# Half of the expert lookups beside the second layer's attention, and a recurrence with streamed weights

## What was changed

The lookup of tiles 0 to 31 (the first half of every sequence) stays in layer 0, half a tile in each round. For tiles 32 to 63 layer 0 writes the row, the query, the indices and the probabilities of each token to memory, and layer 1 does the lookup, two tiles for each sequence, beside the attention of the sequences before. The up halves are multiplied in place by ScalarE and added by TensorE with the identity as the stationary operand; the fourth group takes that way too. In the recurrence the states are now the stationary operand (16 columns) and the weights are streamed (384 columns); each thread writes its own 32 partitions of a bank, input gates and biases are added into the same bank step by step, and the new state is turned back by a transposition and a copy. In layer 1 the three score banks become one for each of the two attentions, the eighth bank takes the up sums, and some buffers are shared.

```diff
+EARLY = TILES // 2
+FFN_FROM = 3
+LAST = FFN_FROM + 2 * EARLY
+LATE = CH - EARLY * STEPS // P        # 2 tiles of each sequence in layer 1
+AHEAD = 3
+FFN_AT = -2
+GATHER_LEAD = 6
...
 # layer 0, GpSimd
-            def gather(t, par):
-                wait_apart(pool, (weights_in, LOADS), (idx_ready, t + 1))
-                for g in range(GROUPS):
+            def gather(m, mp, half):
+                wait_apart(pool, (weights_in, LOADS), (fm_in, 16 * (m + 1)))
+                for g in range(2 * half, 2 * half + 2):
...
 # layer 0, TensorE
+            def gate_inputs(t, s, par):
+                if s == 0:
+                    pe.wait_ge(x_t_ready, t + 1)
+                g = G[s % 2]
+                for k in range(K):
+                    pe.matmul(g[k * QUAD:(k + 1) * QUAD, :], bias_rows[:, k, :], gate_bias[:, :],
+                              start=True, stop=False, skip_group_check=True)
+                for k in range(K):
+                    pe.matmul(g[k * QUAD:(k + 1) * QUAD, P:GW], x_t[par][:, s * B:s * B + QUAD],
+                              w_ih[:, k * GATES * P:(k + 1) * GATES * P], start=False, stop=False, skip_group_check=True)
             def gru_step(n, s, par):
                 if at_least(n, 1) or s:
                     pe.wait_ge(h_ready, STEPS * n + s)
-                for out, g in ((nr_bank[:, 0:KB], 2), (nr_bank[:, KB:2 * KB], 0), (z_bank[:, 0:KB], 1)):
-                    for k in range(K):
-                        c = (k * GATES + g) * P
-                        m = pe.matmul(out[:, k * B:(k + 1) * B], w_hh[:, c:c + P], prev[:, k, :],
-                                      start=(k == 0 and g != 0), stop=True, skip_group_check=True)
+                for k in range(K):
+                    prev = h_t[par][:, k, s - 1, :] if s else h_t[1 - par][:, k, STEPS - 1, :]
+                    m = pe.matmul(G[s % 2][k * QUAD:k * QUAD + B, 0:GATES * P], prev,
+                                  w_hh[:, k * GATES * P:(k + 1) * GATES * P], start=False, stop=True, skip_group_check=True)
+                m.then_inc(gates_ready, 1)
+                if s < STEPS - 1:
+                    gate_inputs(n, s + 1, par)
+            def gru_turn(n, s):
+                pe.wait_ge(h_rows_ready, STEPS * n + s + 1)
+                pe.transpose(G[s % 2][:, 0:P], h_rows[:, :], ident[:, :]).then_inc(h_turned, 1)
...
+                for j in range(GS):
+                    x = pe.matmul(S[0][:, 0:P], ident[:, :], rows[:, g * GS + j, P:2 * P], ...)
 # layer 0, ScalarE
+                nc.scalar.activation(rz[:, :], G[s % 2][:, P:3 * P], ACT.Tanh, scale=0.5).then_inc(rz_tanh, 1)
...
+            def gru_keep(n, s, par):
+                act.wait_ge(h_turned, STEPS * n + s + 1)
+                nc.scalar.copy(h_t[par][:, :, s, :], G[s % 2][:, 0:P]...[:, :, 0:B]).then_inc(h_ready, 1)
+            def scale_up(m, g, js):
+                act.wait_ge(val_ready, GROUPS * m + g + 1)
+                for j in js:
+                    row = rows[:, g * GS + j, P:2 * P]
+                    nc.scalar.activation(row, row, ACT.Copy, scale=val[:, g * GS + j:g * GS + j + 1]).then_inc(up_scaled, 1)
 # layer 0, VectorE: five operations for a recurrence step instead of eight
+                V.scalar_tensor_tensor(np1[:, :], rz[:, 0:P], 1.0, g[:, 0:P], ALU.add, ALU.mult)
+                V.tensor_tensor(np2[:, :], np1[:, :], g[:, 3 * P:GW], ALU.add).then_inc(n_pre, 1)
+                V.scalar_tensor_tensor(h_a[:, :], rz[:, P:2 * P], 1.0, h_rows[:, :], ALU.add, ALU.mult)
+                dve.wait_ge(n_tanh, t)
+                V.scalar_tensor_tensor(h_b[:, :], rz[:, P:2 * P], 1.0, nn[:, :], ALU.subtract, ALU.mult)
+                V.scalar_tensor_tensor(h_rows[:, :], h_a[:, :], 0.5, h_b[:, :], ALU.mult, ALU.subtract).then_inc(h_rows_ready, 1)
...
-            def add_last_up(n, par):
...
 # layer 1
-        SC = [bank(f"SC{i}") for i in range(3)]
+        SA, SF = bank("SA"), bank("SF")
+        U = bank("U")
...
+            for b in range(-AHEAD, 2):
+                one(b, b % 2)
...
+            def gather(y, i):                      # GpSimd, four slots a unit
+                ...
+                    for j in range(g * GS + 4 * i, g * GS + 4 * i + 4):
+                        pool.indirect_dma_start(out=rows[:, j, :], ...).then_inc(rows_in[g], 16)
...
-                before = bank_before(s, 2 * u)
-                if before:
-                    pe.wait_ge(*before)
+                wait(pe, a_exp, UNITS * s + u)
...
-                pe.wait_ge(*bank_before(s + 1 + (u + F_LAG) // UNITS, 2 * t + 1))
+                wait(pe, f_exp, UNITS * s + u)
...
+            def down(y, i):                        # VectorE, four slots a unit
+                ...
+                    for j in range(g * GS + 4 * i, g * GS + 4 * i + 4):
+                        row = rows[:, j, 0:P]
+                        own.mark(V.tensor_tensor_reduce(row, row, fm[:, q, 0:P], 1.0, 0.0, ALU.mult, ALU.add, xd[:, j:j + 1]))
...
+            late = walk_pieces(down, FFN_AT, range(4)) + walk_pieces(gelu_in_, FFN_AT + 4) + walk_pieces(weigh, FFN_AT + 5) \
+                + walk_pieces(add_group, FFN_AT + 9)
```

More of the change, by code:

```diff
@@ L117, in rsqrt, with h1_of, q_of, idx_of @@
     rsqrt_steps(nc, own, out, tmp, width, 3)
-def layer0(nc, d, hidden):
+def h1_of(rec):
+    return rec[:, 0:P]
+def q_of(rec):
+    return rec[:, P:2 * P]
+def idx_of(rec):
+    return rec[:, 2 * P:2 * P + SLOTS]
+def prob_of(rec):
+    return rec[:, 2 * P + SLOTS:MID]
+def layer0(nc, d, hidden, mid):
     with ExitStack() as ctx:
@@ L306, in layer0, with ffn_at, one @@
         LOADS = 16 * (len(consts) + len(spread))
-        XG = GATES * K
+        ZEROED = 8
         block = ctx.enter_context(nc.Block())
-        def rounds(eng, round_):
[L314 to L322, removed]
+        def ffn_at(n):
+            if not FFN_FROM <= n < LAST:
+                return None
+            m, half = divmod(n - FFN_FROM, 2)
+            return m, m % 2, half
+        def rounds(eng, round_):
+            def one(n):
+                round_(n, n % 2, ffn_at(n), ffn_at(n - 1), gru=n < TILES, inputs=n < TILES - 1, mixing=1 <= n <= TILES)
+            for n in range(8):
+                one(n)
+            with eng.Fori(2, TILES // 4 - 1) as i:
+                for r in range(4):
+                    now, before = ((2 * i + (x - FFN_FROM) // 2, (x - FFN_FROM) // 2 % 2, (x - FFN_FROM) % 2)
+                                   for x in (r, r - 1))
+                    round_(4 * i + r, r % 2, now, before)
+            for n in range(TILES - 4, LAST):
+                one(n)
         def at_least(n, v):
@@ L539, in key_products, with add_up, round_ @@
                     m.then_inc(key_scores, 1)
-            def add_up(n, g, mixing):
+            def add_up(n, m, half, e, mixing):
+                g = 2 * half + e
                 if mixing:
-                    pe.wait_ge(key_top, 4 * (n + 1) + 2)
-                pe.wait_ge(diag_ready, GS * (UP_GROUPS * n + g + 1))
+                    pe.wait_ge(key_top, 4 * (n - 1) + 2)
                 for j in range(GS):
[L548 to L552, removed]
+                    if j % 4 == 0:
+                        pe.wait_ge(up_scaled, SLOTS * m + g * GS + j + 4)
+                    x = pe.matmul(S[0][:, 0:P], ident[:, :], rows[:, g * GS + j, P:2 * P],
+                                  start=(e == 0 and j == 0), stop=(e == 1 and j == GS - 1))
+                x.then_inc(group_upped, 1)
+            def round_(n, par, now, before, gru=True, inputs=True, mixing=True):
                 odd = 1 - par
@@ L555, in round_ @@
                     gru_step(n, 0, par)
+                    gru_turn(n, 0)
                 if mixing:
-                    beat(n - 1, odd)
+                    beat(n - 1, odd, before)
+                elif now and before:
+                    pe.wait_ge(half_added, 2 * before[0] + before[2] + 1)
                 if gru:
@@ L824, in gru_step @@
                 if dots:
                     dots(0)
-                own.wait()
-                dve.wait_ge(r_tanh, t)
-                own.then(V.scalar_tensor_tensor(np1[:, :, :], tr[:, :, :], 1.0, hn_b[:, :, :], ALU.add, ALU.mult))
-                V.scalar_tensor_tensor(np2[:, :, :], np1[:, :, :], 0.5, x_of[:, 2, :, :], ALU.mult, ALU.add).then_inc(n_pre, 1)
+                dve.wait_ge(rz_tanh, t)
+                own.then(V.scalar_tensor_tensor(np1[:, :], rz[:, 0:P], 1.0, g[:, 0:P], ALU.add, ALU.mult))
@@ L836, in gru_step @@
+                V.scalar_tensor_tensor(h_rows[:, :], h_a[:, :], 0.5, h_b[:, :], ALU.mult, ALU.subtract
+                                       ).then_inc(h_rows_ready, 1)
                 if dots:
                     dots(2)
-                own.wait()
-                dve.wait_ge(z_tanh, t)
-                own.then(V.scalar_tensor_tensor(zd[:, :, :], tz[:, :, :], 1.0, h_n[:, :, :], ALU.add, ALU.mult))
```

(160 more changed lines are left out.)

578 lines of the change are left out of this document (278 added, 300 removed).

## What the kernel has to compute

```python
def step(h, xt):                      # layer 0, 512 steps in order, 4 threads, 16 sequences
    gh = einsum('kij,kbj->kbi', whh, h) + bhh
    r, z = sigmoid(xr + hr), sigmoid(xz + hz)
    n = tanh(xn + r * hn)
    return (1 - z) * n + z * h
...
out = layer_norm(w_mix @ norm(w_beat @ [gru_out, window_attention] + x) + x)
h = h + out
q = layernorm(h)                      # the expert lookup of layer 0
sub_scores = (Wq q + bq) . keys       # 8 heads, two halves, top 8 of each, top 8 of the 64 pairs
indices, best_s = top 64 experts of 16384, per token
x = gelu(einsum('nd,nhkd->nhk', q, w_down[indices])) * softmax(best_s)
h = h + einsum('nhk,nhkd->nd', x, w_up[indices])
h = h + attention(rms_norm(layernorm(h)))          # layer 1: 8 heads of 64, with rotary positions
h = h + top16_attention(conv(layernorm(h)))        # layer 1: 8 heads of 16
```

## Where the time went without the edit

| | before |
|---|---|
| time, median of 3 runs (lowest to highest) | 8644.22 us (8641.86 to 8654.91) |
| the profiled execution's own time | 8640.38 us |
| its span | 8638.4 us |
| granted TensorE clock, mean of the span | 0.769 |
| TensorE matmuls busy | 7265.1 us (84%) |
| VectorE busy | 6648.3 us (77%) |
| ScalarE busy | 3774.8 us (44%) |
| GpSimd busy | 4258.9 us (49%) |
| expert gathers (GpSimd indirect DMA) | 4096, 974 ns each |

### Its profile

The page is one execution under the profiler, slowest core; times in us unless marked ns, Lnnn a source line. Parts: engine busy times, 40 slices in busy tenths (PEclk is TensorE's granted clock), DMA queues, the critical chain, the costliest instruction groups (busy, mean ns, idle before and its releaser), DMA issues. The chain is left out here.

```text
span 8638.4 us, 149751 instructions
## 1 busy us (share of the span) xinstructions
PE 7265.1 (84%) x43392; PEld 6221.6 (72%) x43392; DVE 6648.3 (77%) x30393; ACT 3774.8 (44%) x11058; POOL 4258.9 (49%) x4379
## 2 busy tenths in 40 slices
PE   7888888888787888878888887399989999989999
PEld 7787878777777877777777786266666666666676
DVE  4777777777777777777777777358888888888896
ACT  3444444444344444434444443145444545445552
POOL 2777777777777777777777777400000000000000
PEclk7676766767777777777667676589988999989995
DMA  2333333333333333333333333200000000000000
GB/s 62 103 104 103 103 103 103 104 102 103 103 102 103 102 104 102 104 104 101 104 103 104 103 103 103 70 2 4 4 5 4 5 4 4 5 4 4 5 2 3
DMA packets 240510, 574.46 MB, mean 67 GB/s; under 512 B 71216, under 2 KB 106032, under 8 KB 239536
## 3 DMA queue, kind: packets, MB, share of 16 engines
q0 software_dynamic: 198656, 541.33, 21.7%
q1 hardware_dynamic: 41136, 25.90, 1.0%
HBM read 558.56 MB, written 8.39 MB: 66 GB/s over the span
## 5 line engine op out<-in xcount | busy, mean ns | idle before, releaser
L394 POOL DMA_INDIRECT rows<-experts_dram,idx_of x4096 | 3991.0, 974 | 1269.0 <-issue 1248.5
L548 PE MATMUL S<-rows,weights_diag_of 128*128 128x128 f32 x6144 | 1039.3, 348 | 325.6 <-ACT weights_diag_of L708 320.9
L548 PEld LDWEIGHTS S<-rows,weights_diag_of 128*128 128x128 f32 x6144 | 1011.7, 262 | 354.9 <-ACT weights_diag_of L708 323.6
L944 DVE CUSTOM_DVE_ANT_0 rows<-rows,q_tok_of 128x128 f32<-128x128 f32 x4096 | 970.2, 287 | 321.6 <-DMA rows<-experts_dram,idx_of 321.3
L444 PEld LDWEIGHTS nr_bank<-h_t_of,w_hh 128*128 128x128 f32 x8192 | 1080.9, 212 | 189.0 <-DVE h_t_of L841 152.1
L444 PE MATMUL nr_bank<-h_t_of,w_hh 128*128 128x16 f32 x8192 | 1077.1, 274 | 120.9 <-DVE h_t_of L841 120.8
L708 ACT ACTIVATE weights_diag_of<-ident,val 128x128 f32<-128x128 f32 x3072 | 918.2, 389 | 30.3 <-DVE val L959 30.3
L1533 ACT ACTIVATE a_p<-SC,a_nmax 128x512 f32<-128x512 f32 x512 | 352.7, 689 | 1119.5 <-DVE a_nmax L1663 1119.5
L1318 POOL TENSOR_TENSOR q_t_seq<-q_t_seq,turned 128x512 f32<-128x512 f32 x64 | 80.9, 1264 | 1499.4 <-DVE turned L1633 1377.5
L1406 PEld LDWEIGHTS AO<-v_a_seq,a_pt 128*128 128x128 f32 x4096 | 571.6, 207 | 225.9 <-issue 194.1
L1454 PE MATMUL SC<-k_f_seq,q_f_seq 64*128 64x512 f32 x1024 | 651.2, 719 | 0.0
(11 more groups left out here) (218 smaller groups left out, 14628.5 us busy)
## 6 DMA issues: line engine op xcount, KB each, us to landing
rows<-experts_dram,idx_of POOLq DMA_INDIRECT x4096
pe_rows<-pe_dram SPq DMA_DIRECT2D x64, 64.0 KB, 1.8
hidden<-h_of SPq DMA_DIRECT2D x64, 64.0 KB, 2.1
h_a_seq<-hidden SPq DMA_DIRECT2D x16, 256.0 KB, 2.7
out<-f_out SPq DMA_DIRECT2D x16, 256.0 KB, 2.5
w_qkv<-qkv_dram SPq DMA_DIRECT2D x1, 1280.0 KB, 5.4
emb<-tok_w_dram,tile_ids POOLq DMA_INDIRECT x64, 2.5
rope<-rope_dram SPq DMA_DIRECT2D x1, 1024.0 KB, 8.1
```

The costliest lines, as they stand in the source:

```text
L394: pool.indirect_dma_start(out=rows[:, j, :], out_offset=None, in_=d["experts"], in_offset=bass.IndirectOffsetOnAxis(ap=idx[par][:, j:j + 1 ...
L548: m = pe.matmul(S[0][:, 0:P], weights_diag[g % 2][:, j, :], rows[:, g * GS + j, P:2 * P], start=(g == 0 and j == 0), stop=(g == UP_GROUPS ...
L944: own.mark(V.tensor_tensor_reduce(row, row, q_tok[par][:, :], 1.0, 0.0, ALU.mult, ALU.add, xd[:, g * GS + j:g * GS + j + 1]))
```

## Expected

Layer 0 was taken as bound by GpSimd's gathers, then VectorE; layer 1 by TensorE and VectorE. From 8644 us, minus 780 gained in layer 0, plus 530 charged to layer 1, came about 8,390 us, range 8,000 to 8,780.

## Measured

Run time went up by 2.1%.

The changed kernel takes 8823.94 us (median of 4 runs, 8817.50 to 8832.37) against 8649.56 us for the kernel before beside it: a ratio of 1.0206, with a 95% interval of 1.0191 to 1.0221. It is slower by 174 us. The profiled execution took 8832.37 us, with a span of 8830.4 us and a mean granted TensorE clock of 0.849 (before 0.769).

What follows compares the result with a forecast made beforehand.

Steps and rivals of the forecast that it cites:

- GpSimd's gathers set the pace of layer 0: Layer 0: 64 gathers of 1.28 us made a round of about 84 us; half a tile needs 41 us, off the path.
- A round of layer 0: Layer 0 after the change: about 49 us of VectorE work plus about 20 us of estimated waits, some 69 us.
- The gain of layer 0: Layer 0: 68 rounds of some 69 us, 4,700 us and a start of 60, against about 5,540 before; 780 us gained.
- the four threads run side by side on TensorE: Layer 0 recurrence: 32-column pieces assumed to overlap as two score products on different row halves do, both lasting 0.69 us.
- the way to a slower kernel that the forecast named: Layer 0: streamed matmuls run serially, some 6 us a step, round about 90 us, kernel about 9,700; chance of slower 0.22.
- the round of a sequence in layer 1: Layer 1: two-tile lookups lengthen a sequence from 187 to about 205 us, 250 us over 14 sequences.
- VectorE's 38 us of new work: Layer 1: lookups of two tiles add 128 dot products and small operations to VectorE, some 38 us a sequence.
- TensorE's new work: Layer 1: lookups of two tiles add 128 matmuls of 0.17 us to TensorE, 22 us a sequence.
- the price of an up addition: Layer 1 on TensorE: each addition matmul priced at 0.17 us, 128 of them 22 us a sequence.
- The lookups ahead of the first unit of attention: Start of layer 1: two rounds ahead of the first unit, paced by gathers, cost another 280 us.

## Afterwards

### Why the prediction was wrong

The forecast was 8,390 us, from 8,000 to 8,780, and faster; the kernel took 8823.94 us against 8649.56, slower by 2.06% (1.91 to 2.21%).

The main cause: the rounds of layer 1, one for each sequence, grew from 182.6 to 246.3 us, where about 205 were forecast, by the lookup's work on VectorE, ScalarE and TensorE. Over 12 rounds that is 765 us; two rounds ahead of them add 111, and the lookups before the first unit of attention 283, against 976 us gained in layer 0. With three quarters of the dot products, seven eighths of the scalings and fifteen sixteenths of the additions left out, and every gather kept, the round fell to 195.6 us and the kernel to 8173.27 us.

- That GpSimd's gathers set the pace of layer 0, and would fall off its path, was right. They had no wait but their own issue before; afterwards they wait for others, 126 us of 510. A round of layer 0 was expected at 69 us, 49 of them VectorE's work and 20 an estimate of waits. The mixing step that stands once in every round came ten times between 2932.9 and 3561.2 us, 69.8 us apart, and VectorE was busy for 361 of 510 us, 49 us a round.
- The gain of layer 0 was put at 780 us and was 976. The round was right, but 68 full rounds were charged; 4546 us hold 65.1 of them, since the last rounds are short: 81 us after the last mixing layer 0 has ended.
- That the four threads run side by side on TensorE was called an assumption; it held. Their records last 503 ns and cost 108 ns each. So the way to a slower kernel that the forecast named, streamed products one after another, did not happen; the kernel got slower by layer 1.
- The step that failed is the round of a sequence in layer 1: from 187 us to "about 205". It took VectorE's 38 us of new work, let 20 of it vanish in gaps, and let TensorE's new work run underneath. VectorE's new work was sized well enough: its busy time in a round rose by 45 us, from 157 to 202. But its gaps did not fill; they grew from 27 to 43 us, most of them waits for TensorE's scores, and both engines had got more to do. With three quarters of the dot products left out, VectorE lost 25.6 us of work, and the round only 13.5, while its waits for scores rose from 31 to 46 us a round. With most of TensorE's additions left out the same waits fell to 16 us, and the round by 17.9.
- Within that step the price of an up addition was misread. It was taken from 510 us of layer 0 before, where the additions have 597 records and 102.0 us of busy time, 0.17 us for each. But a float32 matmul leaves two records (the 3072 additions of the kernel before left 6144), so an addition cost twice that. In layer 1 it took 61.5 us for 512 records, 0.24 us an addition, 31 us a round instead of 22:

```profile
L1545 PE MATMUL U<-rows,ident 128*128 128x128 f32 x512 | 61.5, 280 | 0.0
```

- ScalarE was not in the sum at all. Its eight scalings, 2.4 us together, stood ahead of the copies that TensorE waits for, 12 us of waits a round. Moving them behind, with no work taken away, ended these waits and gave 11 us a round, 8681.97 us in all.
- The lookups ahead of the first unit of attention were put at 280 us and cost 283: from the start of layer 1 to its first score maximum it is 369 us, before it was 86. They run nearly alone, and GpSimd's gathers, 1.25 us each, fill 344 of the 369 us, so that gathers pace them was right. That the number came so near is in part luck: two rounds of 128 gathers at the forecast's own 1.28 us are 328 us, and the sum doesn't say how 280 came of it.
- The loss of one score bank, a rival that the forecast did not name, cost nothing when it alone was put into the kernel before: 1.0005, with an interval of 0.9993 to 1.0017. In the changed kernel TensorE waits 9 us a round for its one bank of attention scores, and what a third bank would give back there was not tried.

Not settled is how the shares add up in detail: what each engine's work costs alone (17.9, 13.5 and, for the order on ScalarE, 11.0 us) comes to 42 us, leaving most of all three kinds of work out together gave 51, and scalings alone were not left out. The lookups ahead of the first unit were read from the trace and not tested by a run.

### What to carry to other kernels

Moving work off a stage that one engine limits pays there, but price the stage that receives it engine by engine, by its own rows: with VectorE at 85% and TensorE at 91% of a round, 45 and 50 us more made the round 61 us longer. Where two engines hand a unit back and forth, gaps of one are not free space, and removing work from one turns in part into waiting for the other. Count records against the instructions of the source before taking busy time per record as the price of an operation.

### What the runs showed of the hardware that was not expected

Streaming a recurrence's weights past 16 stationary columns, four threads on four groups of columns, kept TensorE busy for 0.86 us a step (49.9 us over 58 steps from 3000 to 3510 us). With the weights as the stationary operand it had been up to 3.3 us a step (100.8 and 58.0 us of two groups over 48 steps of the same stretch, an upper bound, since the two overlap):

```profile
L444 PE MATMUL nr_bank<-h_t_of,w_hh 128*128 128x16 f32 x770 | 100.8, 273 | 12.8 <-DVE h_t_of L841 12.8
L444 PE MATMUL z_bank<-h_t_of,w_hh 128*128 128x16 f32 x384 | 58.0, 285 | 0.0
```

A part of that difference is the clock, which was granted at 0.72 there and at 0.88 after. The input gates and biases, which are now formed step by step, add at most 2.1 us a step (66.2 and 53.6 us), so the gain is small on TensorE. The first of these two groups:

```profile
L467 PE MATMUL G<-gate_bias,bias_rows 128*32 128x512 f32 x464 | 66.2, 644 | 0.0
```

The granted clock of this stretch of layer 0 rose from 0.72 to 0.88 though TensorE is busy for less of it, 368 us of 510 instead of 416: here its mean does not follow the busy share. The stretch before:

```profile
3000.00:3510.00 510.00, 415.64 (x2567) 396.50 (x2567) 390.84 (x2290) 218.84 (x760) 387.10 (x401) 0.72 0.36 103
```
